# A windowed multi-level attention and expert kernel: another order of guards, shift, output copies and side work within each pair of score steps

### What does this kernel compute?

```python
x = x + attention(layernorm(x))      # 16 heads of 8 columns
x = x + experts(layernorm(x))        # 8 experts, the top 2 of each row are mixed
```

```python
Kls.append(_pool(k, s)); Vls.append(_pool(v, s))          # s = 8, 16, 32, 64
As = [S[:, :, qg, kg]] + [q_block @ Kprev_l for l in 1..4]
mn = min over levels of (max over keys)                   # one number for each query and head
exps = [exp(A - mn) for A in As]
out = sum over levels of scales[l] * exps[l] @ V_l / esum
```

### Which lines change?

It changes `GUARD_AT`, the function `attend`, the table `beside` in two units and the loop over pairs:

- Within a pair the order is now: scores, outs, `norm` of the ended unit, `shiftT` and `shift load`, both guards and `shift`, the side work of both steps, `values`. Before, `norm` and `values` came between the outs of steps 6 (after out 1 of the next unit) or 2 (after out 5), and guards and transposition stood behind the side work of their step, in steps g, g + 1 (with `shift`), g + 2 and g + 3.
- The transposition and the load are both in the pair after the guards. With `GUARD_AT` 4 the guards of units 1, 2 and 4 are in the pair of steps 4 and 5 and the transposition in that of 6 and 7; those of units 3, 5, 6 and 7 in steps 2 and 4. Before, guards began at steps 4, 3, 2, 2, 2, 2, 2.
- The pooling of batch 1 (`pl`) goes from unit 1, step 9, to unit 2, step 2, and `kp` of batch 1 from unit 2, step 1, to step 4.

GpSimd's `add_bproj` hangs on the steps `guard 4, 0` and `guard 5, 0` of the list and moves with them. SP's own list is not changed.

```diff
--- before.py
+++ after.py
@@ -158,7 +158,7 @@
 ACT_FIRST = {"xT", "qk", "kp", "x2T", "qd", "kd", "k0"}
 APART = {"k0"}
 LAG = 3
-GUARD_AT = [4, 3, 2, 2, 2, 2, 2]
+GUARD_AT = [4, 4, 2, 4, 2, 2, 2]
 
 
 DIRECT = [0, 1, 2, 4]
@@ -180,9 +180,6 @@
 
         u, k = local.pop(0)
         s.append(("out", u, k))
-        if k % 4 == 1:
-            s.extend(norms)
-            norms.clear()
         if k % 4 == 3:
             norms.append(("values", u, k // 4))
         if k == NB // 2 - 1:
@@ -193,8 +190,8 @@
         0: {0: [("v", 0, 0)], 1: [("v", 0, 1), ("kd", 1)], 2: [*[("heads", 1, j) for j in range(GH)], ("pv", 0, 0)], 3: [("pv", 0, 1)],
             4: [("qk", 0, 1, 0)], 5: [("qk", 0, 1, 1), ("pv", 0, 2)], 6: [("kp", 0)], 7: [("pv", 0, 3)]},
         1: {0: [("kd", 2)], 1: [("stat", 1, 0)], 2: [("heads", 2, j) for j in range(GH)], 4: [("stat", 1, 1)], 5: [("apply", 1, 0)],
-            7: [("apply", 1, 1)], 8: [("xT", 1, 0)], 9: [("pl", 1)]},
-        2: {0: [("xT", 1, 1)], 1: [("kp", 1)], 3: [("qk", 1, 0, 0)], 4: [("qk", 1, 0, 1)], 5: [("kd", 4)], 6: [("qk", 1, 1, 0)],
+            7: [("apply", 1, 1)], 8: [("xT", 1, 0)]},
+        2: {0: [("xT", 1, 1)], 2: [("pl", 1)], 3: [("qk", 1, 0, 0)], 4: [("qk", 1, 0, 1), ("kp", 1)], 5: [("kd", 4)], 6: [("qk", 1, 1, 0)],
             7: [("heads", 4, j) for j in range(GH)], 8: [("qk", 1, 1, 1)]},
         3: {0: [("pv", 1, 0)], 1: [("pv", 1, 1)], 3: [("pv", 1, 2)], 5: [("pv", 1, 3)], 7: [("v", 1, 0)], 9: [("v", 1, 1)]},
         4: {7: [("rden", 0)]},
@@ -216,18 +213,15 @@
                     unmasked.append((u, n - 2))
             while len(local) > LAG:
                 attend()
+            s.extend(n for n in norms if n[0] == "norm")
+            if u + 1 < UNITS and i == GUARD_AT[u] + 2:
+                s += [("shiftT", u + 1), ("shift load", u + 1)]
+            if u + 1 < UNITS and i == GUARD_AT[u]:
+                s += [("guard", u + 1, 0), ("guard", u + 1, 1), ("shift", u + 1)]
             for n in (i, i + 1):
                 s += beside.get(u, {}).get(n, [])
-                if u + 1 < UNITS:
-                    first = GUARD_AT[u]
-                    if first <= n < first + 2:
-                        s.append(("guard", u + 1, n - first))
-                    if n == first + 1:
-                        s.append(("shift", u + 1))
-                    if n == first + 2:
-                        s.append(("shiftT", u + 1))
-                    if n == first + 3:
-                        s.append(("shift load", u + 1))
+            s.extend(n for n in norms if n[0] == "values")
+            norms.clear()
         if u == UNITS - 1:
             mask()
             while local:
```

### What did one profiled run look like?

One profiled execution on the slowest core, in us unless ns is written; L12 is line 12 of the kernel. 1 busy time (PEld: TensorE's weight loads), 2 busy tenths in 40 slices (PEclk: granted clock), 3 DMA queues, 4 the chain that ended last, 5 costly groups with the idle time before them and its releaser, 6 DMA issues.

```text
span 286.1 us, 7311 instructions
## 1 busy us (share of the span) xinstructions
PE 268.0 (94%) x2713; PEld 222.8 (78%) x2713; DVE 161.8 (57%) x463; ACT 149.5 (52%) x308; POOL 134.7 (47%) x231
## 2 busy tenths in 40 slices
PE   7999996989997999689989999999999999999994
PEld 6768774878886898659979896778888678888883
DVE  7782460643345402422792266878786987777763
ACT  6764633543474452713738356544686555555551
POOL 7751300230122146204161304886884778888881
PEclk9998898697999999959999999999999999999999
DMA  7211157304009666369675110000000000000000
GB/s 221 61 56 62 57 113 242 73 13 129 2 19 336 231 173 184 94 161 290 135 176 142 39 23 21 2 10 10 11 10 9 10 11 10 9 11 19 9 10 21
DMA packets 19107, 23.04 MB, mean 81 GB/s; under 512 B 8248, under 2 KB 14136, under 8 KB 19072
## 3 DMA queue, kind: packets, MB, share of 16 engines
q1 hardware_dynamic: 17952, 21.69, 26.9%
q10 hardware_dynamic: 1120, 0.89, 1.1%
HBM read 10.93 MB, written 5.24 MB: 57 GB/s over the span
## 4 chain that ended last, share of the span: by engine, by line
PE 69%; DVE 10%; DMA 9%; issue 4%; ACT 3%; SPq 2%; POOL 0%; ACTq 0%; DVEq 0%
PE bank L1138 11%; PE bank L1140 10%; PE bank L1139 10%; PE bank L1330 8%; PE bank L1306 4%; PE bank L1309 4%; DMA k_rows<-arena 3%; PE bank L1292 3%; PE bank L1219 2%; PE bank L1274 2%; PE bank L1181 2%; PE bank L1334 2%; DMA xres<-x 2%; DVE work L1121 2%; PE bank L1232 2%
## 5 line engine op out<-in xcount | busy, mean ns | idle before, releaser
L744 POOL TENSOR_TENSOR work<-work 128x256 f32<-128x256 f32 x110 | 81.7, 747 | 31.5 <-DVE work L1121 18.9
L1121 DVE SCALAR_TENSOR_TENSOR work<-bank,comb,work 128x256 f32<-128x256 f32 x128 | 59.0, 481 | 25.4 <-ACT work L885 23.7
L885 ACT ACTIVATE work<-bank 128x256 f32<-128x256 f32 x128 | 48.5, 385 | 45.6 <-PE bank L1140 41.9
L860 ACT ACTIVATE work<-bank 128x512 f32<-128x512 f32 x64 | 34.8, 594 | 44.1 <-PE bank L1309 32.9
L1330 PE MATMUL bank<-work,vaug 128*64 128x64 f32 x1024 | 42.3, 231 | 0.0
L1330 PEld LDWEIGHTS bank<-work,vaug 128*64 128x64 f32 x1024 | 36.9, 143 | 4.4 <-ACT work L860 0.4
L650 POOL COPY vaug<-vwin 128x64 f32<-128x64 f32 x64 | 12.2, 236 | 53.1 <-PE bank L1334 53.0
L1306 PE MATMUL bank<-bar,ident_r 128*128 128x512 f32 x64 | 31.9, 499 | 1.1 <-issue 0.9
L1309 PEld LDWEIGHTS bank<-qmk,kst 98*128 98x128 f32 x128 | 26.0, 203 | 5.0 <-issue 1.8
L1309 PE MATMUL bank<-qmk,kst 98*128 98x256 f32 x128 | 26.8, 292 | 0.0
L1139 PE MATMUL bank<-arena,xT_hi 128*128 128x512 f32 x64 | 25.1, 392 | 0.0
(11 more groups left out here) (220 smaller groups left out, 541.9 us busy)
## 6 DMA issues: line engine op xcount, KB each, us to landing
w_stage<-w SPq DMA_DIRECT2D x8, 512.0 KB, 4.4
qmk<-qst SPq DMA_DIRECT2D x20, 96.0 KB
qst<-arena SPq DMA_DIRECT2D x12, 128.0 KB, 3.9
kst<-arena SPq DMA_DIRECT2D x9, 128.0 KB, 3.2
qst<-q_rows SPq DMA_DIRECT2D x3, 384.0 KB, 3.9
qmk<-q_rows SPq DMA_DIRECT2D x12, 96.0 KB
p_rows<-kpool SPq DMA_DIRECT2D x2, 512.0 KB, 3.8
attT<-denom SPq DMA_DIRECT2D x8, 128.0 KB, 2.6
```

The costliest lines, as they stand in the source:

```text
L744: gp.tensor_tensor(gacc[t % 2][:, :], gacc[t % 2][:, :], gtmp[(adds - 1) % TMP_RING][:, :], ALU.add).then_inc(acc_done, 1)
L860: act.activation(prob[lo % P_RING][:, :, :, :], bank[sc % SCORE_BANKS][:, :].rearrange("p (c j q) -> p c j q", c=2, j=GH), ACT.Exp).then_i ...
L885: act.activation(sig[hn % SIG_RING][:, :], bank[hn % HID_BANKS][:, HID:2 * HID], ACT.Sigmoid).then_inc(sig_done, 1)
L1121: dve.scalar_tensor_tensor(dst[:, :], bank[hn % HID_BANKS][:, 0:HID], comb[:, t, e:e + 1], sig[hn % SIG_RING][:, :], ALU.mult, ALU.mult).t ...
```

### What were the times without the change?

| | |
|---|---|
| median of 3 runs | 287.54 us |
| lowest, highest | 284.66, 290.64 us |
| profiled execution | 287.94 us, its span 286.1 us |
| mean granted clock of TensorE | 0.964 |
| busy: PE, VectorE, ScalarE, GpSimd | 94%, 57%, 52%, 47% |

### What was predicted before the run?

TensorE, busy 94%, was taken as the bound: its work plus idle gaps plus what low clock adds. From the profiled 287.94 us, gaps -7.5 and clock -4.7 gave 275.7 us, range 271.5 to 284.

### Faster or slower?

New time over old: 0.969, so faster.

The changed kernel took 281.73 us (median of 4 runs, 276.74 to 284.30), the kernel before 286.63 (median of 4). The ratio is 0.969 with a 95% interval of 0.961 to 0.977. Medians here take all runs of a kernel; ratios and their intervals take only the fast runs, those within 1.5% of the fastest of their kernel, and none is given where that leaves a single run. Run again beside other kernels it gave 280.46 (6 runs) against 289.83 (11 runs), ratio 0.972 (0.963 to 0.982). So it is faster, by 8 to 9 us as the ratios have it, though the second interval alone would not quite exclude a gain under 2%.

What follows compares the result with a forecast made beforehand.

Steps and rivals of the forecast that it cites:

- Unit 0 to 1, -2.3: Start of unit 1: earlier transposition, copy and load let TensorE start at 43.95 instead of 46.24; -2.3 us.
- Inside unit 1, -1.3: Transposition in unit 1: placed a pair later, behind the outputs, it no longer waits 1.29 us for the shift; -1.3 us.
- New wait before unit 2, +1.8: Before unit 2: copy behind VectorE's side work makes the load late, a new gap of 1.0 to 2.5 us; +1.8 taken.
- Unit 3, -1.8: Guards in unit 3: unit 4's queries land earlier and the guards come later, so the 1.84 us gap goes; -1.8 us.
- Units 4 and 5, -3.1 and +0.9: Earlier output copy removes the 2.17 and 0.91 us gaps at unit 5's start; late pooled keys of unit 6 add 0.9.
- Unit 6, -1.3, and the small ones, -0.4: Unit 6's transposition loses its 1.31 us wait; two small gaps, in units 4 and 7, go too, -0.4 us together.
- Sum of gaps -7.5: Between 31 and 171 us: all gap terms together, without the clock, take 7.5 us off the kernel's time.
- The clock, -4.7: Low-clock stretches: -3.4 at unit 1 and -3.0 at unit 5, +1.7 at unit 2; together -4.7 us.
- Rival A: Whole kernel: the clock gives nothing, as much low clock as now (20.5 us), elsewhere; 280.4 us, chance 0.20.
- rival B: Wait before unit 2, late SP chain and copy on ScalarE, and one more low stretch take most; 283.6 us, chance 0.18.
- C: Output copies don't come earlier, each waiting for the previous copy-out; only units 1 and 3 gain; 284.3 us, chance 0.04.
- D: ScalarE: a copy ahead of exps 6 and 7 holds them and scores 8 and 9; about 300 us, chance 0.04.

Runs made afterwards that it cites:

- guard2_early: Changed kernel with unit 2's guards and transposition a pair earlier in unit 1, its heads a step earlier, ahead of the statistics; 277.61 us, ratio 0.957 to the kernel before.
- pl_back: Changed kernel with the pooling of batch 1 back at the end of unit 1, before unit 2's first scores; 280.30 us, ratio 0.969 to the kernel before.
- norm_back: Changed kernel with the output copy (norm) back at its old place, between outs 1 and 2 of the next unit; 289.82 us, beside 289.83 for the kernel before.
- norm_alone: Kernel before with only the output copy (norm) moved a pair earlier, behind the pair's outs; 283.73 us, ratio 0.972 to the kernel before.
- guard4_at2: Changed kernel with unit 4's guards in the pair of steps 2 and 3 of unit 3, as before; 282.20 us, beside 289.83 for the kernel before.
- the filling: The same 25 matmuls of 512 columns added to four kernels, in unit 0 and at starts of units 1, 2, 4, 5, 7; 276.96 to 290.76 us.
- after_fill: Changed kernel plus 25 extra 512-column matmuls, in unit 0 and at starts of units 1, 2, 4, 5, 7; 276.96 us, ratio 0.960 to the kernel before.
- pl_after_q: Changed kernel with two side steps of unit 2 exchanged, the queries' matmuls before the pooling; 284.18 us, ratio 0.982 to the kernel before.
- dense_u2: Changed kernel plus eight 512-column matmuls on zeros in front of unit 2's first three scores; 278.53 us, ratio 0.963 to the kernel before.
- before_fill: Kernel before plus 25 extra 512-column matmuls, in unit 0 and at starts of units 1, 2, 4, 5, 7; 290.76 us, ratio 1.002 to the kernel before.
- norm_back_fill: Changed kernel with the output copy at its old place, plus the same 25 matmuls of 512 columns; 282.02 us, ratio 0.979 to the kernel before.

### Why was the prediction right, and where it was not?

- **Unit 0 to 1, -2.3.** Gap from 2.66 to 0.49: -2.2. The load took 3.71 us, the range's slow end, as taken. A bracket of 0.60 in unit 0, where 0.27 were before, was not foreseen; it stands only in executions at full clock there, so it need not come from the change.
- **Inside unit 1, -1.3.** Gone: right.
- **New wait before unit 2, +1.8.** 1.3, in three pieces. Mechanism right (copy behind the side work), load faster than taken (about 2.7 us from issue to scores), the heads' load not foreseen. The bracket before unit 2's first scores is gone both with the transposition early (guard2_early) and with the pooling back in front (pl_back): it took the late transposition and the missing cover together. The sentence on the Trainium skill beside this term (DMA: Bandwidth & Descriptors, Anatomy of one DMA) has no part in the sum, and its fixed cost of 2.0 us is stated there for transfers issued by GpSimd; these are ScalarE's, and took 3.71 us and about 2.7.
- **Unit 3, -1.8.** Right in size. The prediction gave two causes; either is enough by itself (norm_back, norm_alone, guard4_at2).
- **Units 4 and 5, -3.1 and +0.9.** The spread's gap is gone; of the 0.91 behind it 0.46 stays (1.27 in the second profile); the new one at the guards of unit 6 is 1.12 (0.48). Sum -1.5 to the forecast's -2.2, near.
- **Unit 6, -1.3, and the small ones, -0.4.** The 1.31 and unit 4's 0.26 are gone; but ScalarE now makes PE wait 0.69 in unit 7, behind the expert weights' chain, which was 0.17. The small ones come to +0.3.
- **Sum of gaps -7.5.** The brackets between 31 and 171 us add up to 10.9 us before and 4.7 after: -6.2, which is the sum of the items above, and PE's idle time in the whole span fell by 6.4, from 18.1 to 11.7. By span times clock it is -6.7 for this pair of executions, -7.6 over all runs, -8.2 in the batch of 6 and 11, -7.8 with the filling. The forecast lies among these measures, which are all within 1.3 us of it. Against the brackets it gave too much in units 4 and 5 (0.7), in the small ones (0.7) and in unit 0 (0.3), and 0.5 too little at unit 2. The 1.4 us between the brackets of one pair and the mean of all runs stay open.
- **The clock, -4.7.** This step failed. In the one profiled execution it is -5.1, as forecast, but by luck: 1.7 of it is the stretch at 27 us, which was taken as fixed and comes and goes by itself; unit 1 kept 3.4 us of low clock where none was forecast. Over 10 runs of the changed kernel and 38 of before the mean clocks are 0.963 and 0.961, which is under 1 us. The long low stretches at the start of units 1 and 5 did shrink or go, but others of up to 13.6 us came in unit 2 and in unit 7, as these windows of the second profiled execution show:

```profile
59.60:73.20 13.60, 13.41 (x85) 11.81 (x85) 3.76 (x11) 3.52 (x7) 0.00 (x0) 0.50 0.07 23
148.40:151.80 3.40, 3.40 (x45) 3.08 (x44) 0.69 (x1) 0.73 (x2) 1.32 (x2) 0.50 0.25 77
```

  The prediction let unit 2's grow by one step and no other arise, and read the clock of before from a single execution. Rival A, at 0.20, gives 280.4 and is what the medians show (281.73 and 280.46); the time fell inside the range all the same, as its upper end was set for rival B. The Trainium skill's rule named beside it (TensorE: Matmul & The Clock Gate, What's actually happening: a window that runs freely of the kernel) goes with a scatter of 0.950 to 0.979 between runs of one program here; that the clock is a matter of luck alone it would not say, and norm_back (0.936) against after_fill (0.990) shows that it is not.
- **B, C, D.** C fell (the copies come a pair earlier). B's wait exists, at 0.93 us on ScalarE, without a bracket on PE. D did not occur: no kernel with the early copy is slower than the one before.

What stays open: why norm_back has a lower clock than the kernel before (0.936 against 0.961) although it has fewer gaps. Placement of the pooling (pl_back, pl_after_q) is not it; that it comes from more narrow work in one piece once the gaps between are gone was argued only. Nor is it shown what ties low clock to the starts of units: extra 512-column matmuls there raised the clock in all four kernels measured without and with the 25, and in dense_u2, but a gap of 1.7 us stands with low clock in before_fill and without it in norm_back_fill.

### What carries over to other kernels?

On a kernel that TensorE bounds, sum gaps from a timeline; that part of a forecast held within 1.3 us here. Take no term for the clock from one execution: read span and mean clock of many runs, and compare kernels by span times mean clock and by mean clock apart. A step that is moved "behind" something must be followed on the engine that finishes it: here the transposition was moved on TensorE, and it was VectorE's side work that made its copy late.

### What did the hardware show that was not expected?

- Extra TensorE work can pay for itself: eight 512-column matmuls on zeros in one unit cost 2.3 us and raised the mean clock from 0.963 to 0.978; 25 of them in the changed kernel, 4.1 us of work, gave 0.990 and 277.0 us, ratio 0.960 where it has 0.972 (the intervals overlap in part). In norm_back the 25 took 289.8 us to 282.0, although gaps of 1.70 and 1.31 us are in its profile; in the kernel before they gained nothing (290.8 against 291.2).
- Low clock with TensorE fully busy: 10.2 us from 104.5 us on in norm_back, 1 us behind a bracket of 0.47 us.
- The same instructions up to unit 1 ran with 6.8 us of low clock at 26 us in four profiled executions and with none in four others. The stretch cost some 2.4 us and not 3.4, in part because a wait of 0.60 us vanished in it.
- Two loads of 32 KB from one tile, issued one behind the other by ScalarE's queue at 56.30 and 56.99 in the changed kernel, did not land alike: the first let PE start at 59.05, the second landed 4.75 us after its issue, and PE started on it at 61.98.
